# Split contexts for the next batch on GpSimd, and normalising stages in groups of four tiles

**Profile.** One profiled execution on the slowest core, in us unless ns is written; L12 is line 12 of the kernel. 1 busy time (PEld: TensorE's weight loads), 2 busy tenths in 40 slices (PEclk: granted clock), 3 DMA queues, 4 the chain that ended last, 5 costly groups with the idle time before them and its releaser, 6 DMA issues. The chain is left out here.

```text
span 5285.1 us, 83408 instructions
## 1 busy us (share of the span) xinstructions
PE 4743.3 (90%) x29848; PEld 3522.9 (67%) x29848; DVE 3856.2 (73%) x5212; ACT 3187.4 (60%) x4815; POOL 2611.7 (49%) x1723
## 2 busy tenths in 40 slices
PE   6999999999977899699999969775999999999987
PEld 5777777777756677456666659554777777777766
DVE  5898898889874333567776646335988899898874
ACT  5777777777752445356665620234777777777762
POOL 3777777777751322111111142002777777777761
PEclk9999999999988999799999979997999999999998
DMA  1000000000000000222222200111000000000000
GB/s 53 7 1 7 7 1 7 7 7 1 1 17 16 12 0 0 50 40 44 44 49 41 30 34 0 66 44 37 2 6 7 7 1 7 7 7 1 1 4 29
DMA packets 34995, 92.96 MB, mean 18 GB/s; under 512 B 12896, under 2 KB 22368, under 8 KB 33504
## 3 DMA queue, kind: packets, MB, share of 16 engines
q1 hardware_dynamic: 34656, 88.47, 7.5%
HBM read 55.80 MB, written 2.10 MB: 11 GB/s over the span
## 5 line engine op out<-in xcount | busy, mean ns | idle before, releaser
L736 POOL TENSOR_TENSOR L_attn_sums<-L_attn_sums,L_attn_probs 128x1024 f32<-128x1024 f32 x512 | 1226.5, 2396 | 93.1 <-POOL L_attn_sums L736 70.0
L1010 ACT ACTIVATE L_attn_probs<-L_attn_ps_s,L_attn_bias_now 128x512 f32<-128x512 f32 x1664 | 1103.7, 688 | 122.0 <-PE L_attn_ps_s L773 101.6
L914 DVE TENSOR_TENSOR L_attn_ps_x<-L_attn_probs,L_attn_ps_x 128x512 f32<-128x512 f32 x1408 | 979.0, 695 | 156.5 <-ACT L_attn_probs L1010 112.5
L926 DVE TENSOR_TENSOR L_attn_probs<-L_attn_probs,L_attn_ps_x 128x3072 f32<-128x3072 f32 (+2 forms) x384 | 933.6, 2459 | 86.0 <-PE L_attn_ps_x L822 86.0
L1016 ACT ACTIVATE L_attn_probs<-L_attn_probs 128x3072 f32<-128x3072 f32 (+2 forms) x384 | 775.2, 2052 | 141.5 <-DVE L_attn_probs L926 138.3
L809 PE MATMUL L_attn_ps_u<-L_attn_probs,L_attn_v_sb 128*64 128x256 f32 (+1 forms) x6656 | 776.3, 384 | 0.0
L771 PE MATMUL L_attn_ps_s<-L_attn_g_hi,L_attn_ctx_hi 128*128 128x512 f32 x1664 | 712.7, 428 | 43.8 <-ACT L_attn_probs L1010 40.6
L1536 ACT ACTIVATE L_cross_probsT<-L_cross_ps_st 128x512 f32<-128x512 f32 (+1 forms) x832 | 491.9, 597 | 339.2 <-PE L_cross_ps_st L1280 321.1
L773 PE MATMUL L_attn_ps_s<-L_attn_g_hi,L_attn_ctx_lo 128*128 128x512 f32 x1664 | 665.6, 400 | 0.0
L772 PE MATMUL L_attn_ps_s<-L_attn_g_lo,L_attn_ctx_hi 128*128 128x512 f32 x1664 | 665.0, 400 | 0.0
L1418 DVE TENSOR_REDUCE L_cross_part<-L_cross_ps_s 128x1 f32<-128x804 f32 x512 | 497.3, 992 | 212.5 <-PE L_cross_ps_s L1267 210.0
(11 more groups left out here) (285 smaller groups left out, 9000.5 us busy)
## 6 DMA issues: line engine op xcount, KB each, us to landing
L_cross_kx<-A SPq DMA_DIRECT2D x256, 100.5 KB, 2.8
L_attn_ctx_in<-in_ctxT SPq DMA_DIRECT2D x16, 804.0 KB, 4.3
memory_ctx<-in_ctx SPq DMA_DIRECT2D x8, 832.0 KB, 5.9
Bw<-in_ctxT SPq DMA_DIRECT2D x8, 804.0 KB, 4.6
memory_ctxT<-in_ctxT SPq DMA_DIRECT2D x8, 804.0 KB, 4.3
A<-in_L_mlp_w SPq DMA_DIRECT2D x4, 1024.0 KB, 5.9
X<-in_x SPq DMA_DIRECT2D x1, 2048.0 KB, 8.3
L_norm_wq<-in_L_w_wq SPq DMA_DIRECT2D x2, 1024.0 KB, 7.8
```

What stands on the lines that cost most here:

```text
L736: pool.tensor_tensor(both, both, p[:, k:k + 2, :], ALU.add).then_inc(added_up, 1)
L914: dve.tensor_tensor(high[:, :] if k == KT - 1 else ps_x[:, :], tile, ps_x[:, :], ALU.max).then_inc(maxed, 1)
L926: dve.tensor_tensor(s, s, ps_x[:, :].unsqueeze(1).to_broadcast([P, count, W]), ALU.subtract).then_inc(shifted, 1)
L1010: act.activation(probs[j % 2][:, k, :], ps_s[(KT * j + k) % 4][:, :], ACT.Identity, bias=bias_now[:, k:k + 1]).then_inc(taken, 1)
```

**Old kernel.**

| what | before |
|---|---|
| time, median of 3 runs | 5297.0 us (5295.46 to 5300.74) |
| profiled execution: span; time of its own | 5285.1 us; none recorded beside it |
| busy PE, DVE, ACT, POOL, share of the span | 90%, 73%, 60%, 49% |
| granted TensorE clock, 64 to 1700 us | 0.97 of full speed |
| 408.19 to 429.81 us, the last slot of a batch: busy DVE, PE, POOL, ACT | 20.31, 19.85, 16.68, 13.74 of 21.62 us |
| 429.81 to 460.00 us: granted TensorE clock | 0.94 |
| shift by the maximum (L926), idle of DVE before it | 86.0 us over 128 slots |
| low half of a context (L934) | x16, median 1.824 us, most 2.897 us |
| load of a context (L696) | x16, 804 KB, median 4.3 us to landing |

**Computes.**

```python
def L0(x, media, media_mask, ...):          # L3 is the same
    qn = layernorm(x, ln_q_g, ln_q_b)
    q = qn @ Wq * scale
    k, v = jnp.split(media @ Wkv, 2, axis=-1)
    q, k, v = (split_heads(q), split_heads(k), split_heads(v))
    sim = jnp.einsum('bhid,bhjd->bhij', q, k)
    sim = jnp.where(media_mask[:, None, None, :], sim, neg_inf)
    out = jnp.einsum('bhij,bhjd->bhid', softmax(sim), v)
    x = x + jnp.tanh(attn_gate) * (merge_heads(out) @ Wo)
    h = layernorm(x, ln_ff_g, ln_ff_b)
    return x + jnp.tanh(ff_gate) * (gelu(h @ W1) @ W2)
def L1(h, ctx, ...):
    h = h + self_attention(rms_norm(h, ln_in_w))
    h = h + cross_attention(rms_norm(h, ln_post_cross_w), ctx)
    return h + expert_mlp(rms_norm(h, ln_post_attn_w))
x = L3(L2(L1(L0(x, ctx, mask), ctx), ctx), ctx, mask)
```

**Change tried.** The context's halves get two buffers each, by even and odd batch, and the context is loaded in four pieces of 402 columns through two small buffers. From the second batch on, GpSimd splits one piece in each of the slots 2 to 5 of the batch before; ScalarE and VectorE split only the first batch's pieces. The mask's bias is read in place and no longer copied for each batch.

The normalising stages go through four groups of four tiles: eight scaled tiles are held, eight transposes fill two PSUM banks, and ScalarE copies a bank at once. Weight products, or the high halves of split weights, are spread behind the groups; the first low half stays on GpSimd and the others go to VectorE. The stage that only transposes reads `X` directly. The loops over tiles are unrolled.

```diff
-    def tensor(self, pe):
-        pe.wait_ge(self.loaded, 32)
-        for n, (h0, f) in enumerate(self.groups):
+    def tensor(self, pe, q):
+        if q == 0:
+            pe.wait_ge(self.loaded, 32)
+        for n in (2 * q, 2 * q + 1):
+            h0, f = self.groups[n]
             if n >= 4:
                 pe.wait_ge(self.copied, n - 3)
             for i in range(4):
...
                                 self.wk[:, h0 + i, :], start=True, stop=True)
             ins.then_inc(self.made, 1)
 
-    def scalar(self, act):
-        for n, (h, f) in enumerate(self.groups):
+    def scalar(self, act, q):
+        for n in (2 * q, 2 * q + 1):
+            h, f = self.groups[n]
             act.wait_ge(self.made, n + 1)
             act.activation(self.st.A[:, f, h * C:(h + 4) * C], self.prod[n % 4][:, :], ACT.Copy,
                            scale=self.scale).then_inc(self.copied, 1)
-        act.wait_ge(self.wo_loaded, 48)
-        act.activation(self.g[:, 1:2], self.g[:, 0:1], ACT.Tanh).then_inc(self.gate_ready, 1)
+        if q == 1:
+            act.wait_ge(self.wo_loaded, 48)
+            act.activation(self.g[:, 1:2], self.g[:, 0:1], ACT.Tanh).then_inc(self.gate_ready, 1)
 
     def gpsimd(self, pool):
         pass
...
                 sp.dma_start(staging[:, at:at + source.shape[1]], source).then_inc(loaded, 16)
                 at += source.shape[1]
 
-    def tensor(self, pe):
+    def tensor(self, pe, q):
         pass
 
-    def scalar(self, act):
-        for loaded, (inputs, staging, hi, lo) in zip(self.loaded, self.pieces):
-            act.wait_ge(loaded, 16 * len(inputs))
+    def scalar(self, act, q):
+        i = q - 1
+        if 0 <= i < len(self.pieces):
+            inputs, staging, hi, lo = self.pieces[i]
+            act.wait_ge(self.loaded[i], 16 * len(inputs))
             act.activation(hi, staging, ACT.Copy).then_inc(self.hi_ready, 1)
 
+    def low(self, eng, i):
+        inputs, staging, hi, lo = self.pieces[i]
+        eng.wait_ge(self.hi_ready, i + 1)
+        eng.tensor_tensor(lo, staging, hi.bitcast(F32), ALU.subtract)
+
     def gpsimd(self, pool):
-        for i, (inputs, staging, hi, lo) in enumerate(self.pieces):
-            pool.wait_ge(self.hi_ready, i + 1)
-            pool.tensor_tensor(lo, staging, hi.bitcast(F32), ALU.subtract)
+        self.low(pool, 0)
 
     def vector(self, dve):
-        pass
+        for i in range(1, len(self.pieces)):
+            self.low(dve, i)
...
+    GROUP = 4
+    GROUPS_OF_TILES = NT // GROUP
     with Phase(nc, name) as ph:
-        xn = [ph.sb(f"xn{i}", [P, D]) for i in range(2)]
+        xn = [ph.sb(f"xn{i}", [P, D]) for i in range(2 * GROUP)]
         rows = ph.sb("rows", [P, 4, NT])
         gs = ph.sb("gs", [P, 2, 2])
-        turned = [ph.ps(f"turned{i}", [P, BANK]) for i in range(2)]
+        turned = [[ph.ps(f"turned{i}_{f}", [P, BANK]) for f in range(2)] for i in range(2)]
...
             chain = Chain(dve, chain_sem)
             if fresh:
-                with dve.Fori(0, NT) as j:
+                for j in range(NT):
                     tile_statistics(dve, st, j).then_inc(chain_sem, 1)
                 chain.add(NT)
                 chain.wait()
             if kind != "plain":
                 row_statistics(dve, chain, st.stats, rows, eps, kind == "rms", root_asked, root_taken)
-            with dve.Fori(0, NT // 2) as i:
-                for par in range(2):
-                    j = 2 * i + par
-
-                    dve.wait_ge(turn_done, j + 1)
+                for j in range(NT):
+                    if j >= 2 * GROUP:
+                        dve.wait_ge(turn_done, j - 2 * GROUP + 1)
+                    out, x = xn[j % (2 * GROUP)][:, :], st.X[:, j, :]
                     if kind == "ln":
-                        ins = dve.tensor_scalar(xn[par][:, :], st.X[:, j, :], rows[:, 0, bass.ds(j, 1)],
-                                                rows[:, 1, bass.ds(j, 1)], ALU.subtract, ALU.mult)
-                    elif kind == "rms":
-                        ins = dve.tensor_scalar(xn[par][:, :], st.X[:, j, :], rows[:, 1, bass.ds(j, 1)], None,
-                                                ALU.mult)
+                        ins = dve.tensor_scalar(out, x, rows[:, 0, j:j + 1], rows[:, 1, j:j + 1], ALU.subtract, ALU.mult)
                     else:
-                        ins = dve.tensor_copy(xn[par][:, :], st.X[:, j, :])
+                        ins = dve.tensor_scalar(out, x, rows[:, 1, j:j + 1], None, ALU.mult)
                     ins.then_inc(xn_ready, 1)
             if beside:
                 beside.vector(dve)
 
         @block.tensor
         def _(pe):
-            pe.sem_inc(turn_done, 2)
-            if beside:
-                beside.tensor(pe)
-            with pe.Fori(0, NT // 2) as i:
-                for par in range(2):
-                    pe.wait_ge(xn_ready, 2 * i + par + 1)
-                    pe.wait_ge(copied, 2 * i + par + 1)
+            for q in range(GROUPS_OF_TILES):
+                if q >= 2:
+                    pe.wait_ge(copied, 2 * (q - 1))
+                for i in range(GROUP):
+                    j = GROUP * q + i
+                    if kind == "plain":
+                        tile = st.X[:, j, :]
+                    else:
+                        tile = xn[j % (2 * GROUP)][:, :]
+                        pe.wait_ge(xn_ready, j + 1)
                     for f in range(2):
-                        ins = pe.transpose(turned[par][:, f * P:(f + 1) * P], xn[par][:, f * P:(f + 1) * P],
-                                           st.ident[:, :])
+                        ins = pe.transpose(turned[q % 2][f][:, i * P:(i + 1) * P], tile[:, f * P:(f + 1) * P], st.ident[:, :])
                     ins.then_inc(turn_done, 1)
+                if beside:
+                    beside.tensor(pe, q)
 
         @block.scalar
         def _(act):
-            act.sem_inc(copied, 2)
-            if beside and fresh:
-                beside.scalar(act)
             if kind != "plain":
                 act.wait_ge(root_asked, 1)
                 act.activation(rows[:, 1, :], rows[:, 1, :], ACT.Sqrt).then_inc(root_taken, 1)
-            if beside and not fresh:
-                beside.scalar(act)
             if gain:
                 act.wait_ge(gain_loaded, 32 if shift else 16)
-            with act.Fori(0, NT // 2) as i:
-                for par in range(2):
-                    j = 2 * i + par
-                    act.wait_ge(turn_done, j + 3)
-                    for f in range(2):
-                        to = st.XT[:, f, bass.ts(j, P)]
-                        src = turned[par][:, f * P:(f + 1) * P]
-                        if kind == "ln":
-                            ins = act.activation(to, src, ACT.Identity, scale=gs[:, 0, f:f + 1],
-                                                 bias=gs[:, 1, f:f + 1])
-                        elif kind == "rms":
-                            ins = act.activation(to, src, ACT.Copy, scale=gs[:, 0, f:f + 1])
-                        else:
-                            ins = act.activation(to, src, ACT.Copy)
+            for q in range(GROUPS_OF_TILES):
+                act.wait_ge(turn_done, GROUP * (q + 1))
+                for f in range(2):
+                    to = st.XT[:, f, q * BANK:(q + 1) * BANK]
+                    src = turned[q % 2][f][:, :]
+                    if kind == "ln":
+                        ins = act.activation(to, src, ACT.Identity, scale=gs[:, 0, f:f + 1], bias=gs[:, 1, f:f + 1])
+                    elif kind == "rms":
+                        ins = act.activation(to, src, ACT.Copy, scale=gs[:, 0, f:f + 1])
+                    else:
+                        ins = act.activation(to, src, ACT.Copy)
                     ins.then_inc(copied, 1)
+                if beside:
+                    beside.scalar(act, q)
...
-        ctx_in = ph.sb("ctx_in", [P, S_EVEN])
-        ctx_hi = ph.sb("ctx_hi", [P, KT * P], F32R)
-        ctx_lo = ph.sb("ctx_lo", [P, KT * P], F32R)
+        ctx_in = [ph.sb(f"ctx_in{i}", [P, CHUNK]) for i in range(2)]
+        ctx_hi = [ph.sb(f"ctx_hi{i}", [P, KT * P], F32R) for i in range(2)]
+        ctx_lo = [ph.sb(f"ctx_lo{i}", [P, KT * P], F32R) for i in range(2)]
...
+        PIECES = len(EVEN_CHUNKS)
+        PIECE_IN = {2: 0, 3: 1, 4: 2, 5: 3}
+
+        def raw(b, piece):
+            return ctx_in[piece % 2][:, :]
+
+        def hi_part(b, piece):
+            c, w = EVEN_CHUNKS[piece]
+            return ctx_hi[b % 2][:, c:c + w]
+
+        def lo_part(b, piece):
+            c, w = EVEN_CHUNKS[piece]
+            return ctx_lo[b % 2][:, c:c + w]
+
...
-            def load(b):
-                sp.dma_start(ctx_in[:, :], io["ctxT"][bass.ds(b, 1), :, :].rearrange("a c s -> (a c) s")).then_inc(ctx_loaded, 16)
-
-            load(0)
+            def load(b, piece):
+                c, w = EVEN_CHUNKS[piece]
```

(127 more changed lines are left out.)

**Effect.** Change in run time: -2.4%.

The changed kernel takes 5171.39 us (median of 4 runs, 5161.56 to 5183.14) against 5298.87 us for the kernel before (5295.46 to 5304.17). The ratio is 0.9763, with a 95% interval of 0.9749 to 0.9776: 127.5 us less.

The account below looks back on a forecast made before the run. VectorE was taken to hold the path at each change of batch. Gains of 42 us there and 60 in the normalising stages, minus 8 for first loads, sum to 94, shaded to 89: likeliest 5208 us, range 5165 to 5250.

Parts of the forecast that it names:

- The change of batch: In the two grouped attentions: about 2.4 us off VectorE's path plus some TensorE idling, 3 us for each of 14, 42 us.
- what stands behind the delay: At a change of batch: some TensorE idling behind VectorE's late shift should go too, beyond the 2.4 us of delay.
- little of the delay would be given back: At a change of batch: VectorE is busy 20.3 of 21.6 us, so most of the 2.4 us saved stays saved.
- GpSimd's pieces: In attention slots: 402 columns cost some 1.9 us; GpSimd idles 1.37 us, so runs at most about half a microsecond late.
- The way to a slower kernel: GpSimd's 56 pieces slow VectorE by 1.9 us a slot: gain gone, about 5310 us; chance of slower 0.02.
- The first context's two rounds of loads: At each grouped attention's start: two dependent rounds of loads cost some 4 us, minus 8 us in the sum.
- The normalising stages: Eight stages, 60 us saved: 7 for each of two with products, 10 each of two with split weights, expert 12, others 14.
- The stall behind GpSimd: In the second normalising stage before the change: VectorE stalls during GpSimd's 9.02 us of low halves; copies end at 1585.74.

**Why the prediction was right, and where its sizes were off.**

The direction and the places were right. Of the 123.0 us between the two traces, the eight normalising stages give 76.5 and the two grouped attentions 48.2; the forecast had 60 and 34 for them, and shaded the sum of 94 to 89. Both terms were too small, so the measured 127.5 us lies near the fast end of the stated range (5171 us, in 5165 to 5250).

**The change of batch: forecast 2.4 us of delay and some TensorE idling, 3 us for each of 14; measured 3.65.** The delay is the time by which VectorE's shift by the maximum comes late behind a subtraction and a copy of the mask's bias. It was read from one change of batch, and that was one of the two longest: there the shift came 3.80 us after the maximum, at twelve of the 14 it came 3.52. It now comes 1.44 after it. So 2.08 us came off, not 2.4. The term that was too small is what stands behind the delay, put at 0.6 us. In the kernel before, TensorE waited for the late shift and its granted clock over the interval was 0.94 at all 14 changes (matmuls of 0.63 us in place of 0.40); now it is 1.00. With an extra VectorE subtraction put back in that place alone, intervals with the same work took 24.25 us at full clock and 25.86 at 0.93: the fall of the clock is worth about 1.6 us. 2.08 and 1.6 make the measured 3.65. The 0.94 stood in the table of the profile before, and the forecast did not price it. That the total of 3 us came close was in part luck: one term was too long and the other too short.

**What made the attention's gain was taking two operations out of the one place where VectorE held all others.** With the halves still held twice and made ahead, the subtraction put back alone cost 0.86 us where the clock held and 2.5 to 3.6 where it fell, 20.8 us over the 14 changes. The other was the copy of 13 columns of bias: it took 1.25 us beside a GpSimd addition and 0.16 without one, and with it the shift came 3.52 us after the maximum, against 2.35 with the subtraction alone. The copy was not put back by itself, so its share is read from these lines. With the pieces made by ScalarE and VectorE, spread over four slots, the attentions lost only 3.0 of their 48.2 us, although VectorE did 48 us more work. So GpSimd was not needed: the spreading was. The forecast argued that little of the delay would be given back, since VectorE is busy 20.3 of 21.6 us in such a slot. Nothing was given back, but the 48 us more on VectorE show that its busy share was not what set the time.

**GpSimd's pieces, forecast 1.9 us each and out of the way: right.** They take about 1.67 us, and the slots that hold them kept their 22.06 to 22.84 us. The way to a slower kernel, pieces that slow VectorE by 1.9 us a slot, did not come about.

**The first context's two rounds of loads, forecast 4 us at each start: measured 2.9 and 1.3** (from an attention's first matmul to its first maximum). The pieces land in 2.4 us; the forecast had only the 4.3 us of the whole context to go by.

**The normalising stages, forecast 60 us: measured 76.5, more in every one.** With products 10.6 and 11.3 in place of 7 each; before the MLPs 11.2 and 11.3 for 10; before the experts 14.3 for 12; the other three 17.8 for 14. Two things were missed. Unrolling was not priced: the first stage's 16 statistics took 7.81 us in a loop and take 5.33 without it. And the stages were summed as if one engine set the pace, while several causes held one another. Put back alone, single-tile copies cost 15.5 us, and the weights' work ahead with all low halves on GpSimd 13.1; the latter with two scaled tiles in place of eight cost 38.6. Eight tiles let VectorE finish its scalings before GpSimd's long subtractions begin; with two, or in the kernel before, single scalings took up to 4.6 us before an MLP and 6.7 before the experts. The stall behind GpSimd, which the forecast named, was not the longest: in the stage before the first MLP VectorE had by then idled 7.16 us, as the two tiles waited for copies that stood behind the weights' high halves on ScalarE. The other 38 us of the 76.5 lie among the wide copies, the transposes in groups of four, the unrolled loops, and the stage that only transposes and now reads `X` directly (7.0 us); these were not undone together, so their shares remain open.

**What blurs whole times.** With the attention changed and the stages as before, the kernel took 5289.23 us, only 0.9968 of before, although both attentions were 22.6 and 23.2 us shorter in the traced run: there the untouched self attention ran 43 us longer, much of it at TensorE's lower clock. The sum by stages is therefore safer than that run's time. The 127.5 us agree with the traces' 123.0, in which self attention differs by 2.0 us.

**What to carry to other kernels.**

A lump of work on a path that all engines wait for costs its delay and, where TensorE's clock falls over the wait, that too; cut into pieces and spread over slots with waits of their own, the same work was nearly free here, on either engine. A tiny operation in such a place can cost as much as a large one, when it is held by a neighbour. Read a delay at all its repetitions before multiplying it. Before pricing a stage by its busiest engine, see which buffers tie the engines together: a little more depth can move an operation out of another's way. Where an untouched stage swings by more than the effect, compare stages and not whole times.

**What the runs showed of the hardware.**

VectorE and GpSimd held one another up, by the order of their starts. With GpSimd's addition started 0.18 us earlier, VectorE's two-input subtraction took 2.80 us; when VectorE was first by 0.03 us it took 1.82, and GpSimd's addition took 2.94 in place of 1.29. The Trainium skill, "SBUF — State Buffer", section "SBUF: two separate sides", says that the two engines share a port pair under an exclusive lock, held for the whole instruction, for VectorE operations with two SBUF inputs (against a GpSimd operation that reads SBUF) or in a two-port mode. The traces agree for the two-input subtraction. Operations with one tile as input were held too: a scaling took 4.35 us beside a low half and 0.41 elsewhere, the bias copy 1.25 and 0.16; whether they ran in a two-port mode no run here shows.

TensorE's granted clock fell to its lower level, 1.2 GHz, and stayed there while the engine was busy. In the run with the attention changed and the normalising stages as before, self attention had two stretches of 47.8 us at 0.50 of full speed, with TensorE busy all of the time. Each began within 1.3 us after a TensorE wait of 2.26 us for ScalarE. The same wait, 2.26 or 2.27 us, stands six times in this stage in that run, in the kernel before and in the changed one; two of the 18 were followed by a fall. The stage took 393.7, 395.7, 418.1 and 436.6 us in the traces of four kernels that share its code. Why some of these waits bring a fall and others do not, no run here settles.
